# A decoder layer on one core: the row maximum of the second attention is taken off in PSUM

**Profiler page.** How to read it: one execution, slowest core, us unless ns; L and a number is a source line. 1 busy time by engine, 2 the same in 40 slices (tenths; PEclk the granted TensorE clock), 3 DMA queues, 4 the chain that set the end, 5 groups by cost and what they waited for, 6 DMA issues and landing times.

```text
span 710.8 us, 15975 instructions
## 1 busy us (share of the span) xinstructions
PE 551.9 (78%) x5566; PEld 449.4 (63%) x5567; DVE 387.8 (55%) x772; ACT 268.9 (38%) x555; POOL 175.8 (25%) x166
## 2 busy tenths in 40 slices
PE   4767789999999999760005999999999999996440
PEld 4535656677777777560004789898998998985110
DVE  0252847888898888738001353544534535442664
ACT  0011535777768777660002233233232332330022
POOL 1900203352534444301770000000000000001773
PEclk9975578999999999955556999999999999999555
DMA  8910012122221313000222011011110111101343
GB/s 284 360 57 0 1 62 93 63 95 93 82 100 63 119 61 121 32 0 7 103 105 68 28 47 60 15 59 59 44 59 30 44 59 44 59 30 37 106 144 108
DMA packets 41711, 53.36 MB, mean 75 GB/s; under 512 B 3921, under 2 KB 36849, under 8 KB 41425
## 3 DMA queue, kind: packets, MB, share of 16 engines
q1 hardware_dynamic: 38272, 42.33, 18.1%
q0 software_dynamic: 3120, 8.52, 3.8%
q10 hardware_dynamic: 288, 2.10, 0.8%
HBM read 34.06 MB, written 18.87 MB: 74 GB/s over the span
## 4 chain that ended last, share of the span: by engine, by line
PE 55%; DVE 18%; issue 9%; POOL 9%; ACT 5%; DMA 3%; DVEq 0%; POOLq 0%; ACTq 0%; SPq 0%
PE bank L772 6%; PE bank L773 6%; PE bank L776 6%; PE bank L793 6%; PE bank L794 6%; PE bank L792 6%; DVE work L1188 4%; POOL x_by_slot L419 4%; POOL work L435 4%; DVE rmax L1181 2%; PE bank L605 2%; PE bank L455 2%; PE bank L618 2%; PE bank L667 2%; PE bank L758 2%
## 5 line engine op out<-in xcount | busy, mean ns | idle before, releaser
L1046 ACT ACTIVATE work<-bank,b1s 128x256 f32<-128x256 f32 x192 | 80.6, 471 | 175.3 <-PE bank L776 175.3
L794 PE MATMUL bank<-w_hi_bf_lo_f,XT 128*128 x384 | 104.7, 273 | 0.0
L792 PE MATMUL bank<-w_hi_bf_lo_f,XT 128*128 x384 | 104.7, 273 | 0.0
L793 PE MATMUL bank<-w_hi_bf_lo_f,XT 128*128 x384 | 104.7, 273 | 0.0
L1415 DVE COPY stage<-bank 128x1024 uint16<-128x1024 uint16 x24 | 16.6, 691 | 153.2 <-PE bank L758 153.2
L772 PE MATMUL bank<-stage,w_hi_bf_lo_f 128*128 128x256 bf16 x384 | 96.5, 278 | 4.2 <-DVE stage L1415 4.2
L773 PE MATMUL bank<-stage,w_hi_bf_lo_f 128*128 128x256 f16 x384 | 96.6, 278 | 0.0
L389 POOL TENSOR_TENSOR w_hi_bf_lo_f<-stage,w_hi_bf_lo_f 128x1024 f32 (+1 forms) x32 | 68.2, 2132 | 114.1 <-ACT w_hi_bf_lo_f L960 114.1
L776 PE MATMUL bank<-stage,w_hi_bf_lo_f 128*128 128x256 bf16 x384 | 74.8, 277 | 0.0
L424 POOL DMA_INDIRECT XT<-y_by_slot,zidx x1 | 1.0, 988 | 279.5 <-DMA y_by_slot<-work 279.5
L1427 DVE TENSOR_TENSOR XT<-work,XT 128x1024 f16<-128x1024 f32 x48 | 58.8, 1225 | 1.7
(11 more groups left out here) (243 smaller groups left out, 1214.2 us busy)
## 6 DMA issues: line engine op xcount, KB each, us to landing
stage<-in_w SPq DMA_DIRECT2D x32, 512.0 KB, 3.3
x_by_slot<-w_hi_bf_lo_f SPq DMA_DIRECT2D x1, 6144.0 KB, 22.4
stage<-x_by_slot SPq DMA_DIRECT2D x24, 256.0 KB, 2.8
y_by_slot<-work SPq DMA_DIRECT2D x24, 256.0 KB, 2.1
XT<-in_xT ACTq DMA_DIRECT2D x2, 1024.0 KB, 6.4
X<-in_x SPq DMA_DIRECT2D x1, 2048.0 KB, 11.7
out_x<-X SPq DMA_DIRECT2D x16, 128.0 KB, 1.7
w_hi_bf_lo_f<-in_wqx SPq DMA_DIRECT2D x1, 512.0 KB, 7.6
```

The lines of the kernel that those rows point to most:

```text
L792: mm(dst, hi, w[:, 0:D], start=(m == 0), stop=False)
L793: mm(dst, hi, w[:, D:2 * D].bitcast(F16), start=False, stop=False)
L794: last = mm(dst, lo, w[:, 0:D], start=False, stop=(m == IC - 1))
L1046: last = A(e_h[:, m * SW:(m + 1) * SW], bank[m // 2][:, (m % 2) * SW:(m % 2 + 1) * SW], ACT.Gelu, bias=b1s[:, bass.ds(e * IC + m, 1)])
```

**Timings so far.**

| what | value |
|---|---|
| time, median of 3 (range) | 711.1 us (709.49 to 711.8) |
| the profiled execution: time, span | 712.54 us, 710.8 us |
| mean granted TensorE clock | 0.86 |
| TensorE / VectorE / ScalarE / GpSimd busy, 241 to 264 us (23 us in the second attention) | 21.83 / 20.06 / 17.00 / 9.13 us |
| granted clock in that stretch | 1.00 |
| VectorE subtraction of the maximum, L1188, x64 | 43.9 us, 685 ns each |
| VectorE maximum, L1181, x64 | 43.8 us, 684 ns each |
| exponential, L904, x64: busy; idle before it | 40.3 us; 33.1 us, of it 31.8 for the subtraction |
| transposes of the exponentials, L618, x256: idle before them | 11.2 us, for the exponential |
| the rest of the expert weights on GpSimd, L389, x32: busy | 68.2 us (first form) |

**Reference program.**

```python
qp = q @ Wq.T                       # 256 -> 256
k, v = split(latent_kv @ Wkv_expand.T)
scores = einsum('bhqd,bhkd->bhqk', qh, kh) * 16 ** -0.5
scores = where(causal, scores, finfo.min)
attn = softmax(scores)              # 16 heads, 128 x 128 each
out = einsum('bhqk,bhkd->bhqd', attn, vh) @ Wout.T
x = layernorm(x + out)
```

**Modification.** The scores stay in PSUM. VectorE still takes the row maximum; its upper 16 bits are read as bf16, and one small subtraction gives the rest in bf16. TensorE adds minus both to the scores in the bank, with two products of a negated identity (`shift`), and the exponential reads the bank. The next scores of a bank now wait for the exponential. Q is projected without padding (256 columns in place of 512): two heads share a strip of 32 rows of Q, and K's columns have zeros for the other head. The filler product ahead of each group's transposes is gone. The high half of the expert weights is now made by GpSimd and no longer by ScalarE, and the order of work is new on TensorE, ScalarE and VectorE.

```diff
-        q_hi, k_hi = [[work(2 * m + i, D).bitcast(BF16) for i in range(2)] for m in range(2)]
-        q_lo, k_lo = [[wk[:, (2 * m + i) * 512 + D:(2 * m + i + 1) * 512].bitcast(F16) for i in range(2)] for m in range(2)]
+        q_hi = [work(i, P).bitcast(BF16) for i in range(2)]
+        q_lo = [wk[:, i * 512 + P:i * 512 + D].bitcast(F16) for i in range(2)]
+        k_hi = [work(2 + i, D).bitcast(BF16) for i in range(2)]
+        k_lo = [wk[:, (2 + i) * 512 + D:(3 + i) * 512].bitcast(F16) for i in range(2)]
...
+        rmax_hi = [t[:].bitcast(BF16).rearrange("p (g h) -> p g h", h=2)[:, :, 1] for t in rmax]
+        rmax_lo = [sb(f"rmax_lo{i}", [P, NS], BF16) for i in range(2)]
...
+            pool.tensor_scalar(negidb[:], ident[:], -1.0, None, ALU.mult).then_inc(neg_id, 1)
...
                 raw, hi, lo = item(half, p, u)
+                pool.wait_ge(ld_st[u], 16 * (b + 1))
+                pool.tensor_copy(hi, raw).then_inc(x_hi, 1)
                 pool.wait_ge(x_hi, 2 * b + u + 1)
...
-            def q_proj(b, part, first):
+            def q_proj(b, first):
 
                 if first:
                     pe.wait_ge(l_tev, NS * 2)
                     pe.wait_ge(x_ws, 6)
-                elif part == 0:
+                else:
                     pe.wait_ge(x_klo, b)
-                for n in range(part * HC // 2, (part + 1) * HC // 2):
+                for n in range(DC):
                     dst = bank[4][:, n * P:(n + 1) * P]
                     for c in range(DC):
                         hi = x1T_hi[:, c, bass.ds(b, 1), :].rearrange("p a t -> p (a t)")
...
                         mm(dst, w_hi, hi, start=(c == 0), stop=False)
                         mm(dst, w_hi, lo, start=False, stop=False)
                         last = mm(dst, w_lo, hi, start=False, stop=(c == DC - 1))
-                if part == 1:
-                    last.then_inc(x_q, 1)
+                last.then_inc(x_q, 1)
 
...
                 if not early:
-                    pe.wait_ge(x_sub, 4 * b + 2 * half)
+                    pe.wait_ge(x_exp, 4 * b + 2 * half)
                 for j in (2 * half, 2 * half + 1):
                     mm(bank[j % 2][:].rearrange("p (g s) -> p g s", g=HC), identb[:], maskb[:].unsqueeze(1).broadcast_to([P, HC, P]),
                        start=True, stop=False, skip_group_check=True)
                 for c in range(HC):
-                    cs = slice(c * P, (c + 1) * P)
+                    cs, qs = slice(c * P, (c + 1) * P), slice(c // 2 * P, (c // 2 + 1) * P)
                     for qx, kx, end in ((q_hi, k_hi, False), (q_hi, k_lo, False), (q_lo, k_hi, c == HC - 1)):
                         for j in (2 * half, 2 * half + 1):
                             sl = slice(CMP * j, CMP * (j + 1))
-                            last = mm(bank[j % 2][:, cs], qx[p][sl, cs], kx[p][sl, cs], start=False, stop=end, skip_group_check=True)
+                            last = mm(bank[j % 2][:, cs], qx[p][sl, qs], kx[p][sl, cs], start=False, stop=end, skip_group_check=True)
                             if end:
                                 last.then_inc(x_s, 1)
+
+            def shift(b, j):
+
+                n = 4 * b + j
+                bk = bank[j % 2][:].rearrange("p (g s) -> p g s", g=HC)
+                pe.wait_ge(x_ml, n + 1)
+                mm(bk, negidb[:], rmax_hi[j % 2].unsqueeze(2).broadcast_to([P, HC, P]), start=False, stop=False, skip_group_check=True)
+                mm(bk, negidb[:], rmax_lo[j % 2][:].unsqueeze(2).broadcast_to([P, HC, P]), start=False, stop=True,
+                   skip_group_check=True).then_inc(x_inj, 1)
 
             def t2(b, j, early):
                 n = 4 * b + j
                 if not early:
                     pe.wait_ge(x_tev, n - 1)
-
-                mm(bank[2 + j % 2][:].rearrange("p (g s) -> p g s", g=HC), identb[:],
-                   maskb[:].unsqueeze(1).broadcast_to([P, HC, P]), start=True, stop=True)
                 pe.wait_ge(x_exp, n + 1)
                 for c in range(HC):
                     last = nc.tensor.transpose(bank[2 + j % 2][:, c * P:(c + 1) * P], pr[j % 2][:, c * P:(c + 1) * P], ident[:])
...
                     if not first:
                         pe.wait_ge(x_on, b)
                 for c in range(HC):
-                    h = NS * c + j
+                    h = c // 2 * 2 * NS + 2 * j + c % 2
                     dst = bank[7][:, h * (HD + 1):(h + 1) * (HD + 1)]
                     hi, lo = pT_hi[j % 2][:, c * P:(c + 1) * P], pT_lo[j % 2][:, c * P:(c + 1) * P]
                     mm(dst, hi, v_hi[p][:, h, :], start=True, stop=False)
...
                 if not last:
-                    q_proj(b + 1, 0, False)
-                t2(b, 0, first)
+                    q_proj(b + 1, False)
+                shift(b, 0)
                 if not first:
                     pv2(b - 1, 3, 1 - p, False)
-                if not last:
-                    q_proj(b + 1, 1, False)
+                shift(b, 1)
                 if where >= 3:
                     pe.wait_ge(x_vev, b + 1)
                     hidden(b - 3)
+                t2(b, 0, first)
                 s2(b, 1, p, False)
-                t2(b, 1, first)
                 if not first:
                     oT_(b - 1, second, where >= 3)
+                t2(b, 1, first)
                 pv2(b, 0, p, first)
                 if not last:
                     k_proj(b + 1)
-                t2(b, 2, False)
+                shift(b, 2)
                 pv2(b, 1, p, first)
+                shift(b, 3)
                 if not last:
                     v_proj(b + 1, False, where >= 3)
                 if not first:
                     wo_(b - 1, second, where >= 2)
-
-            q_proj(0, 0, True)
-            q_proj(0, 1, True)
+                t2(b, 2, False)
+
...
-                act.wait_ge(x_sub, n + 1)
+                act.wait_ge(x_inj, n + 1)
                 if not early:
                     act.wait_ge(x_t, n - 1)
-                A(pr[j % 2], sc[j % 2], ACT.Exp, scale=float(HD) ** -0.5).then_inc(x_exp, 1)
+                A(pr[j % 2], bank[j % 2][:], ACT.Exp, scale=float(HD) ** -0.5).then_inc(x_exp, 1)
 
             def tev2(b, j, early):
                 n = 4 * b + j
...
 
             def q_part(b, p):
                 act.wait_ge(x_q, b + 1)
-                A(q_hi[p], bank[4][:], ACT.Copy).then_inc(x_qhi, 1)
+                A(q_hi[p], bank[4][:, 0:D], ACT.Copy).then_inc(x_qhi, 1)
 
...
-            def part(b, half, p, u):
-
-                raw, hi, _lo = item(half, p, u)
-                act.wait_ge(ld_st[u], 16 * (b + 1))
-                A(hi, raw, ACT.Copy).then_inc(x_hi, 1)
-
             def batch(b, half, p, where):
                 first, last = where == 0, where == B - 1
                 if not first:
                     tev2(b - 1, 3, False)
                 e2(b, 0, first)
                 if not last:
-                    context(b + 1, True)
-                part(b, half, p, 0)
-                tev2(b, 0, first)
+                    q_part(b + 1, 1 - p)
                 e2(b, 1, first)
                 if not last:
-                    q_part(b + 1, 1 - p)
+                    context(b + 1, True)
+                tev2(b, 0, first)
+                if where >= 3:
+                    hidden_out(b - 3)
                 tev2(b, 1, first)
-                e2(b, 2, False)
+                if where >= 2:
+                    x2_norm(b - 2)
                 if not last:
                     k_part(b + 1, 1 - p)
-                if where >= 3:
-                    hidden_out(b - 3)
-                if where >= 2:
-                    x2_norm(b - 2)
-                tev2(b, 2, False)
+                e2(b, 2, False)
                 e2(b, 3, False)
                 if not last:
                     v_part(b + 1, 1 - p)
                 if where >= 2:
                     keep_x2(b - 2)
-                part(b, half, p, 1)
+                tev2(b, 2, False)
                 if where >= 2:
                     x2T_out(b - 2, False)
 
...
-            def sub2(b, j, early):
-                n = 4 * b + j
-                dve.wait_ge(x_mx, n + 1)
-                if not early:
-                    dve.wait_ge(x_exp, n - 1)
-                V.tensor_tensor(out=four(sc[j % 2]), in0=four(bank[j % 2][:]), in1=rmax[j % 2][:].unsqueeze(2).broadcast_to([P, 4, P]),
-                                op=ALU.subtract).then_inc(x_sub, 1)
+            def low2(b, j):
+
+                dve.wait_ge(x_mx, 4 * b + j + 1)
+                V.tensor_tensor(out=rmax_lo[j % 2][:], in0=rmax[j % 2][:], in1=rmax_hi[j % 2], op=ALU.subtract).then_inc(x_ml, 1)
 
             def q_rest(b, p):
                 dve.wait_ge(x_qhi, b + 1)
-                V.tensor_tensor(out=q_lo[p], in0=bank[4][:], in1=q_hi[p], op=ALU.subtract).then_inc(x_qlo, 1)
+                V.tensor_tensor(out=q_lo[p], in0=bank[4][:, 0:D], in1=q_hi[p], op=ALU.subtract).then_inc(x_qlo, 1)
 
...
                 max2(b, 0)
```

(52 more changed lines are left out.)

**Outcome.** Slower: a run takes 11.1% more time than it did.

The changed kernel takes 790.07 us (median of 4 runs, 786.94 to 792.08) where the kernel before takes 711.39 us beside it: a ratio of 1.1108, with a 95% interval of 1.1062 to 1.1153. It is slower by 79 us, far outside the range that was predicted.

The account below looks back on a forecast made before the run. A loop of dependences in the second attention was taken as the bound: 13.0 us a turn against 12.25, +11 us over some 15 turns, less perhaps 1 us for smaller weight split and shorter start: 721 us, range 704 to 731.

Parts of the forecast that it names:

- the sign: Whole kernel: slower than the kernel before, with chance 0.69, against 0.24 faster and 0.07 within 0.3%.
- four tiny subtractions on VectorE: Second attention, each batch: added VectorE work, given no duration of its own; VectorE as a whole has some 2.7 us less.
- The sum: Second attention's loop of dependences: durations of about 6.1, 4.2 and 2.7 us added to 13.0 us a turn, against 12.25.
- the predicted path: Second attention: last exponential to context cast, GpSimd's rests, cast and power, then ScalarE to the last two exponentials; 13.0 us.
- the 11 us forecast: Second attention: the longer turn, 13.0 against 12.25 us, adds 11 us over some 15 turns.
- the 2.7 us of VectorE work: Second attention, each batch: VectorE has some 2.7 us less to do, while TensorE has nothing less.
- The other side: Second attention: subtractions were the loop; turn falls to TensorE's work, near 11.2 us, about 695 us; faster had chance 0.24.

**Why the prediction was wrong.**

It forecast 721 us, with 731 us as the upper bound; the kernel takes 790 us. It had the sign, but from a cause that is worth some 4 us of the 79.

**The main cause.** The second attention's loop handles 16 batches, one a turn. In each, GpSimd runs two casts and two subtractions of 128x1024 in SBUF. Two kinds of small VectorE operation with their inputs in SBUF, when they begin meanwhile, end only when GpSimd's does. One is the subtraction that gives the rest of the row maximum: it took up to 1.80 us instead of 0.16. The other, called the scale here, multiplies minus the mean by the reciprocal deviation for the layer norm: 1.25 us on average instead of 0.15. One run replaced that subtraction by an operation of the same size that reads PSUM, computed the scale with one factor as a scalar operand, and changed nothing else. It took 715.0 us: these holds and what followed from them are 75 of the 79 us. This run is called the run without holds below.

The Trainium skill, on the page "SBUF — State Buffer", section "Who interferes with whom", says that VectorE and GpSimd share a pair of SBUF ports under an exclusive lock, and that a VectorE instruction with two SBUF inputs contends with a GpSimd instruction that reads SBUF. It says that a VectorE tensor_scalar can contend too, in a mode that uses both ports, where whichever engine issues first has the pair for its whole instruction. The traces agree: 1.70 us for the one with two inputs and 1.70 us for a tensor_scalar of four bf16 elements, both ending 0.02 us after GpSimd's, and 0.16 us for the one that reads PSUM. Which mode the held tensor_scalar was in, no row shows.

**The step that failed: "four tiny subtractions on VectorE".** The sum gave them next to nothing. It also went from GpSimd's power (the reciprocal deviation) straight to ScalarE's normalisation. Between the two stands VectorE's scale, and ahead of the scale in VectorE's queue stand the last two maxima with their small subtractions. In one turn of the changed kernel GpSimd's power ends at 246.36 us and the scale at 249.75, 3.4 us later; in the run without holds it is 0.24 us (234.97 to 235.21). Over the loop the two kinds take 44.7 and 20.0 us. In the runs where they are not held they take 10.4 and 2.4 us, so 51.9 us is stretch. The sum added durations engine by engine and never asked what runs on another engine at that moment. The kernel before gave no sample of a hold on the scale: it took at most 0.16 us there, and in the turn read GpSimd was idle when it ran (247.36 us, between 245.26 and 252.09).

**The step that was left out: TensorE's clock.** The prediction took every product at full speed. The holds make TensorE wait (in one turn 0.73, 1.80 and 0.84 us within 5.3 us), and the granted clock is 0.51 over the next 3.1 us. The end of the turn, the transposes of x2 (the layer norm's result), the output products and the transposes of the third group, takes 3.14 us of chain there and 1.68 us in the run without holds (0.37, 0.87 and 0.44). The filler's absence is not the reason, as with the filler put back the kernel took 794.4 us.

The two steps account for one turn. From one of GpSimd's context operations to the next it lasts 17.29 us in the changed kernel and 12.79 us in the run without holds, 4.50 us less. From that operation to the end of the scale it is 7.60 against 4.45 us, 3.15 us for the holds; from there to the next scores 3.91 against 2.56 us, 1.35 us at the low clock. By that turn's shares the 75 us are some 52 us of holds and some 23 us of clock: an estimate, as turns differ, while the total is measured. Freeing the scale alone gave 10 us though it took 16.8 us of stretch away; the wait for the held subtraction and the low clock behind it were still there.

**The step that held in its length, not in its path.** The prediction followed the new order from the last exponential to the context's cast (6.1 us), through GpSimd to the power (4.2 us) and back to the last exponential (2.7 us), 13.0 us in all. In the run without holds one turn took 12.79 us (GpSimd's context operation at 230.76 and 243.55 us), and these parts 6.2, 4.3 and 2.3 us. But the profile's chain of that turn does not go through GpSimd:

```profile
230.78 0.61 ACT work L927
...
232.16 0.61 DVE rmax L1189
...
234.10 0.61 DVE work L1211
...
234.76 0.18 PE bank L646
...
235.67 0.21 PE bank L595
...
236.10 0.37 PE bank L665 x2
236.47 0.87 PE bank L681 x4
237.33 0.44 PE bank L632 x4
237.77 0.43 PE bank L606 x2
```

It goes through VectorE's queue (two maxima, L1189; a copy; the rest of a group's transposes, L1211) and then TensorE's own: the product with V (L646), the V projection (L595), the transposes of x2 (L665), the output product (L681), a group's transposes (L632) and the next scores (L606). The normalised x2 was ready at 235.85 us, before TensorE came to it at 236.10, and the last exponential ended at 237.30, before the next scores at 237.77. So the predicted path and this one are nearly level, and that the sum of the one fits the turn is in part luck. No engine is busy all the time; the fullest, TensorE, has 162 of 180 us.

The effect over the whole loop was smaller than the 11 us forecast. The late turns are 12.8 us against 12.3 before, but the first five are together 1.3 us shorter, and from first to last maximum it is 196.1 us against 193.6 us. In the measured time it is 3.7 us, 0.6%. So without the holds the change is still slightly slower: the 2.7 us of VectorE work that it takes out of a batch were not what set the turn.

**The other side.** 695 us, if TensorE's own work were the limit at 11.2 us a turn. The run without holds shows that it is not: its steady turn is 12.79 us.

**What to carry to other kernels.**

When work moves to GpSimd, list the small VectorE operations on SBUF that can start under it, and put up to the whole GpSimd instruction's length behind each of them in the sum, not their own 0.16 us. Here a subtraction of four elements took as long on average (0.70 us) as the 128x512 one it replaced. Let one input come from PSUM, or move GpSimd's long instructions to where no such operation is due. After that, look at whether TensorE still waits long enough to lose its clock. Moving the work to another engine can cost by itself: with the two casts back on ScalarE the changed kernel gained 44 us, but once nothing was held the same move lost 21 us.

**What the runs showed of the hardware.**

A tensor_scalar without a second SBUF tensor was held too: 1.70 us on 128x4 bf16 elements under GpSimd's 2.12 us subtraction, while a tensor_scalar on 128x1 f32 took 0.20 us under the same. The two differ in type, size and source, and no run tells which of these decides. VectorE was held by GpSimd's cast as well as by its subtraction (0.84 us, end at 247.35 against 247.34 us). GpSimd's own operations kept their length (2.12 to 2.13 us for the subtraction in all these runs, 2.13 us before). Whether shorter GpSimd instructions with the same total would shorten the holds was not tried.
